# Mixture of experts behind a vision tower: choosing experts from raw logits in two parts, dispatching in fp32, and computing the gates beside the experts

### Which function is being tuned?

```python
h = tok_tower(x)                                      # (128 images, 16 windows, C=256), plus one class row each
h = concat([cls_tok, h], axis=1)                      # 18 rows an image
n = layernorm(h);  s = n @ n.T                        # per image, 18 x 18
h = h + softmax(s, axis=1) @ n
h = h + ffn(layernorm(h))

def ffn(x):                                           # per image: T=18 rows, E=16 experts, K=2
    cap = int(K * max(1, T / E))                      # 2 places per expert and image
    gate_probs = softmax(x @ w_router)                # (18, 16)
    top_k_probs, ei = top_k(gate_probs, 2)            # ties: the lowest expert
    pos = place of the row in its expert's queue (all first choices, then all second); pos >= cap is dropped
    buf[ei, pos] = x                                  # (E, cap, C): dispatch
    o = (silu(buf @ w_gate) * (buf @ w_fc)) @ w_proj  # H = 128
    return sum_k top_k_probs[k] * o[ei[k], pos[k]]    # combine
```

### What was edited?

- The experts are chosen from the raw logits (before they are multiplied by 1/std, which is positive and the same for all experts of a row). The choice is made in two parts, tiles 0 to 13 and tiles 14 to 18 (`RANKED`). The steps of part 0 stand between the last `add`s of attention on VectorE; the steps of part 1 and the second lot's 1/std alternate with the `pick`s of dispatch (`settled_beside`: one `pick` every third wait).
- 1/std is computed for tiles 0 to 15 and for 16 to 18 in two calls instead of one.
- The counts of earlier rows (`rank`) are made in two parts, the second after the dispatch of tile 9, in PSUM banks 6 and 7.
- Dispatch multiplies the fp32 rows by an fp32 `disp`, one fp32 matmul for each half of the channels instead of two in fp32r. The rounding on ScalarE and the subtraction on GpSimd are gone. `disp` has 4 buffers instead of 2.
- GpSimd normalizes tiles 2, 5, 8, 11 and 17, ScalarE the other 14.
- Softmax: VectorE's steps to the exponent come after the last `pick`, ScalarE's Exp after its last move of dispatch, and the remaining gate steps on VectorE after the product of expert 1.

```diff
-EARLY_NORMALS = 14
+DISPS = 4
-LO_SLOTS = 8
-        n_lo = sb("n_lo", [P, LO_SLOTS, C], F32R)
-        n_hi = sb("n_hi", [P, NT, C], F32R)
-        disp = sb("disp", [P, 2, E, TI, CAP], F32R)
+        disp = sb("disp", [P, DISPS, E, TI, CAP])
-        n_made, hi_rounded, rows_split = sem("n_made"), sem("hi_rounded"), sem("rows_split")
+        n_made, pool_n_made = sem("n_made"), sem("pool_n_made")
+        ln2_done, gate_max, hot_made = sem("ln2_done"), sem("gate_max"), sem("hot_made")
@@ -321,9 +319,12 @@
         def class_images(lot):
             return GI * GROUPS[lot][0], GI * len(GROUPS[lot])
 
-        LN2_DONE = len(LOTS) * (2 + NR + 1) + NT + 7 + (NT - LATE) + 2 + NR
-        GATE_MAX = LN2_DONE + 3
-        HOT_DONE = GATE_MAX + 3 + 5 + 1 + 5
+
+        RANKED = (range(0, LATE - 2), range(LATE - 2, NT))
+        RANK_AT, LATE_NORMALS = 9, 13
+        POOL_NORMALS = (2, 5, 8, 11, 17)
+        ACT_NORMALS = tuple(t for t in range(NT) if t not in POOL_NORMALS)
+        ACT_AHEAD = 6
 
         def lot_of(t):
             return next(i for i, lot in enumerate(LOTS) if t in lot)
@@ -519,12 +520,13 @@
             for t in LOTS[1]:
                 weight_rows(t)
 
-            for t in range(NT):
-                pool.wait_ge(hi_rounded, t + 1)
-                if t >= LO_SLOTS:
-                    pool.wait_ge(disp_done, t - LO_SLOTS + 1)
-                pool.tensor_tensor(n_lo[0:R, t % LO_SLOTS, :], n_rows[0:R, t, 0:C], n_hi[0:R, t, :].bitcast(F32),
-                                   ALU.subtract).then_inc(rows_split, 1)
+            def normal2(t):
+                pool.wait_ge(ln2_done, lot_of(t) + 1)
+                pool.tensor_scalar(n_rows[0:R, t, 0:C], h_rows[0:R, t, 0:C], row_mv[0:R, t, 0:1], row_rstd[0:R, t:t + 1],
+                                   ALU.subtract, ALU.mult).then_inc(pool_n_made, 1)
+
+            for t in POOL_NORMALS:
+                normal2(t)
 
         @block.scalar
         def _(act):
@@ -765,24 +767,30 @@
                 rows_move(t)
             for t in LOTS[1]:
                 weigh(t)
-            act.wait_ge(p2v, GATE_MAX)
-            act.activation(gt1[0:R, :, :], gt1[0:R, :, :], ACT.Exp).then_inc(gate_exp, 1)
+
             def normal2(t):
-
-                if t < NT:
-                    act.activation(n_rows[0:R, t, 0:C], h_rows[0:R, t, 0:C], ACT.Identity, bias=row_shift[0:R, t:t + 1],
-                                   scale=row_rstd[0:R, t:t + 1]).then_inc(n_made, 1)
-                if 1 <= t <= NT:
-                    act.wait_ge(n_made, t)
-                    act.activation(n_hi[0:R, t - 1, :], n_rows[0:R, t - 1, 0:C], ACT.Copy).then_inc(hi_rounded, 1)
-
-            for t in range(EARLY_NORMALS):
-                normal2(t)
-            for t in range(NT):
+                act.activation(n_rows[0:R, t, 0:C], h_rows[0:R, t, 0:C], ACT.Identity, bias=row_shift[0:R, t:t + 1],
+                               scale=row_rstd[0:R, t:t + 1]).then_inc(n_made, 1)
+
+            def dispatched(t):
                 act.wait_ge(disp_done, t + 1)
                 act.activation(xb[:, :, t, :, :], ps[:, t % 4, 0:2 * ES].rearrange("p (m e s) -> p m e s", m=2, e=E),
                                ACT.Copy).then_inc(disp_moved, 1)
-                normal2(t + EARLY_NORMALS)
+
+            early = [t for t in ACT_NORMALS if t < LATE]
+            act.wait_ge(ln2_done, 1)
+            for t in early[:ACT_AHEAD]:
+                normal2(t)
+            for t in range(NT):
+                dispatched(t)
+                if t + ACT_AHEAD < len(early):
+                    normal2(early[t + ACT_AHEAD])
+                if t == LATE_NORMALS:
+                    act.wait_ge(ln2_done, 2)
+                    for late in ACT_NORMALS[len(early):]:
+                        normal2(late)
+            act.wait_ge(gate_max, 1)
+            act.activation(gt1[0:R, :, :], gt1[0:R, :, :], ACT.Exp).then_inc(gate_exp, 1)
 
             def silu(e):
                 act.wait_ge(up_done, e + 1)
@@ -1233,23 +1241,32 @@
             for t in LOTS[1]:
                 mix(t)
 
-            pe.wait_ge(p2v, HOT_DONE)
-            pe.matmul(ps[0:R, 4, 0:NT * E], earlier_r[0:R, :], hot[0:R, 0, :, :], start=True, stop=True)
-            pe.matmul(ps[0:R, 5, 0:NT * E], same_seq_r[0:R, :], hot[0:R, 0, :, :], start=True, stop=False)
-            pe.matmul(ps[0:R, 5, 0:NT * E], earlier_r[0:R, :], hot[0:R, 1, :, :], start=False, stop=True)\
-                .then_inc(ranked, 1)
-            for t in range(NT):
-                pe.wait_ge(rows_split, t + 1)
+            def rank(lot):
+                lo, hi = RANKED[lot][0], RANKED[lot][-1] + 1
+                pe.wait_ge(hot_made, lot + 1)
+                pe.matmul(ps[0:R, 6, lo * E:hi * E], earlier_r[0:R, :], hot[0:R, 0, lo:hi, :], start=True, stop=True)
+                pe.matmul(ps[0:R, 7, lo * E:hi * E], same_seq_r[0:R, :], hot[0:R, 0, lo:hi, :], start=True, stop=False)
+                pe.matmul(ps[0:R, 7, lo * E:hi * E], earlier_r[0:R, :], hot[0:R, 1, lo:hi, :], start=False, stop=True)\
+                    .then_inc(ranked, 1)
+
+            def dispatch(t):
+                if t in POOL_NORMALS:
+                    pe.wait_ge(pool_n_made, POOL_NORMALS.index(t) + 1)
+                else:
+                    pe.wait_ge(n_made, ACT_NORMALS.index(t) + 1)
                 pe.wait_ge(disp_made, t + 1)
                 if t >= 4:
                     pe.wait_ge(disp_moved, t - 3)
                 for m in range(2):
-                    for n, first_part in ((n_hi[0:R, t, P * m:P * m + P], True),
-                                          (n_lo[0:R, t % LO_SLOTS, P * m:P * m + P], False)):
-                        last = pe.matmul(ps[:, t % 4, ES * m:ES * m + ES], n, disp[0:R, t % 2, :, :, :],
-                                         start=first_part, stop=not first_part)
+                    last = pe.matmul(ps[:, t % 4, ES * m:ES * m + ES], n_rows[0:R, t, P * m:P * m + P],
+                                     disp[0:R, t % DISPS, :, :, :], start=True, stop=True)
                 last.then_inc(disp_done, 1)
 
+            rank(0)
+            for t in range(NT):
+                dispatch(t)
+                if t == RANK_AT:
+                    rank(1)
 
             def up(e):
                 if e == 0:
@@ -1711,15 +1728,19 @@
             def settled():
                 dve.wait_ge(p2v, n2)
 
-            def find_rstd(tiles, mean, variance_):
+            def find_rstd(tiles, mean, variance_, settled=settled, done=None):
                 lo, hi = tiles[0], tiles[-1] + 1
                 settled()
                 step(dve.tensor_scalar(row_var[0:R, lo:hi], variance_, EPS, None, ALU.add))
                 settled()
                 rsqrt(step, settled, row_var[0:R, lo:hi], row_rstd[0:R, lo:hi], hi - lo)
                 settled()
-                step(dve.scalar_tensor_tensor(out=row_shift[0:R, lo:hi], in0=mean, scalar=-1.0,
-                                              in1=row_rstd[0:R, lo:hi], op0=ALU.mult, op1=ALU.mult))
+                shift = dve.scalar_tensor_tensor(out=row_shift[0:R, lo:hi], in0=mean, scalar=-1.0,
+                                                 in1=row_rstd[0:R, lo:hi], op0=ALU.mult, op1=ALU.mult)
+                if done is None:
+                    step(shift)
+                else:
+                    shift.then_inc(done, 1)
 
             def row_stats(t):
                 step(dve.bn_stats(stat6[0:R, t, :], h_rows[0:R, t, 0:C]))
@@ -1800,97 +1821,151 @@
                 if i >= 3:
                     add(i - 3)
                 beside_early(i)
+            tk = take[0:R, :, :].rearrange("p (t e) s -> p t e s", t=NT)
+            gi = give[0:R, :, :].rearrange("p (t e) s -> p t e s", t=NT)
+            first_hot, second_hot = hot[0:R, 0, :, :].bitcast(F32), hot[0:R, 1, :, :].bitcast(F32)
+            lg = logit[0:R, :, :]
+            by_seq = own_seq[0:R, :].unsqueeze(1).unsqueeze(3).broadcast_to([R, E, TI, CAP])
+
+            def per_slot(dst, src, t, slot, made_sem):
+                dve.tensor_tensor(dst[0:R, slot, :, :, :],
+                                  src[0:R, E * t:E * t + E, :].unsqueeze(2).broadcast_to([R, E, TI, CAP]),
+                                  by_seq, ALU.mult).then_inc(made_sem, 1)
+
+            def pick(t):
+                if t >= DISPS:
+                    dve.wait_ge(disp_done, t - DISPS + 1)
+                per_slot(disp, take, t, t % DISPS, disp_made)
+
+            def part(lot):
+                lo, hi = RANKED[lot][0], RANKED[lot][-1] + 1
+                left = h_rows[0:R, lo:hi, CW:HW]
+
+                def wide(col):
+                    return col.unsqueeze(2).broadcast_to([R, hi - lo, E])
+
+                return left, gt1[0:R, lo:hi, :], gt2[0:R, lo:hi, :], gate_col[0:R, lo:hi], wide, lo, hi
+
+            def peak(lot, k, settled=settled):
+
+
+                left, g1, g2, col, wide, lo, hi = part(lot)
+                left = left if k == 0 else g1
```

(141 more changed lines are left out.)

### What did one profiled run look like?

How to read it: one execution, slowest core, us unless ns; L and a number is a source line. 1 busy time by engine, 2 the same in 40 slices (tenths; PEclk the granted TensorE clock), 3 DMA queues, 4 the chain that set the end, 5 groups by cost and what they waited for, 6 DMA issues and landing times.

```text
span 742.4 us, 15843 instructions
## 1 busy us (share of the span) xinstructions
PE 670.8 (90%) x5229; PEld 621.7 (84%) x5229; DVE 490.4 (66%) x1590; ACT 382.3 (52%) x793; POOL 294.0 (40%) x217
## 2 busy tenths in 40 slices
PE   2888899999999999999999999999998576189998
PEld 2778799999999999999999999999987455078877
DVE  3585676858677685868668586866776467851156
ACT  2354555555556555555655555565343454673443
POOL 2002644654546564453656445365300344340000
PEclk9799999999999999999999999999999998689999
DMA  9854072442516244251715335170022007400012
GB/s 251 246 163 126 1 205 69 134 124 75 156 42 198 55 143 118 80 143 55 198 39 158 101 97 137 61 198 9 1 74 56 21 16 209 132 1 1 0 48 81
DMA packets 56649, 74.67 MB, mean 101 GB/s; under 512 B 5203, under 2 KB 54055, under 8 KB 56615
## 3 DMA queue, kind: packets, MB, share of 16 engines
q1 hardware_dynamic: 55239, 72.80, 34.9%
q10 hardware_dynamic: 1376, 1.42, 0.7%
HBM read 69.34 MB, written 4.85 MB: 100 GB/s over the span
## 4 chain that ended last, share of the span: by engine, by line
PE 83%; DVE 10%; ACT 2%; DMA 2%; issue 1%; POOL 1%; ACTq 0%; DVEq 0%; POOLq 0%; SPq 0%
PE ps L824 30%; PE ps L983 9%; PE ps L1013 9%; PE ps L975 5%; PE ps L1262 4%; PE ps L865 3%; PE ps L889 2%; PE ps L1305 2%; PE ps L850 2%; PE ps L878 2%; PE ps L1274 2%; PE ps L1180 2%; PE ps L900 2%; PE ps L1286 1%; DMA w_conv<-in_conv_w 1%
## 5 line engine op out<-in xcount | busy, mean ns | idle before, releaser
L467 POOL TENSOR_TENSOR x_lo<-x_raw,x_hi 128x1512 fp32r<-128x1512 f32 (+1 forms) x43 | 149.9, 3486 | 264.9 <-DVE patch L1514 107.3
L824 PE MATMUL ps<-x_hi,w_hi 128*128 128x378 f32 (+1 forms) x564 | 177.7, 359 | 6.2 <-DVE x_hi L1368 3.3
L824 PE MATMUL ps<-x_lo,w_hi 128*128 128x378 f32 (+1 forms) x376 | 129.4, 344 | 0.0
L824 PE MATMUL ps<-x_hi,w_lo 128*128 128x378 f32 (+1 forms) x376 | 129.2, 344 | 0.0
L824 PEld LDWEIGHTS ps<-x_hi,w_hi 128*128 128x128 f32 x564 | 104.5, 192 | 8.5 <-DVE x_hi L1368 3.9
L1610 DVE BATCH_NORM_STATS2 stats<-tok 126x6 f32<-126x256 f32 x160 | 63.1, 420 | 50.5 <-ACT tok L619 50.5
L983 PE MATMUL ps<-qk,pe_t 128*126 128x112 f32 x640 | 82.4, 271 | 0.0
L1013 PE MATMUL ps<-spread,tok 126*128 126x112 f32 (+1 forms) x640 | 77.7, 276 | 2.8 <-DVE spread L1668 2.8
L1013 PEld LDWEIGHTS ps<-spread,tok 126*128 126x128 f32 x640 | 73.8, 192 | 5.8 <-DVE spread L1668 5.6
L983 PEld LDWEIGHTS ps<-qk,pe_t 128*126 128x126 f32 x640 | 76.7, 190 | 0.0
L563 ACT ACTIVATE pe_t<-ps 128x378 f32<-128x378 f32 (+1 forms) x96 | 46.2, 482 | 59.0 <-PE ps L824 59.0
(11 more groups left out here) (295 smaller groups left out, 1219.7 us busy)
## 6 DMA issues: line engine op xcount, KB each, us to landing
x_raw<-in_x SPq DMA_DIRECT2D x32, 756.0 KB
x_raw<-in_x SPq DMA_DIRECT2D x16, 792.0 KB
x_raw<-in_x SPq DMA_DIRECT2D x64, 94.5 KB
x_raw<-in_x SPq DMA_DIRECT2D x32, 112.2 KB
x_raw<-in_x SPq DMA_DIRECT2D x32, 99.0 KB
h_rows<-tower_rows SPq DMA_DIRECT2D x18, 127.0 KB
out_rows<-y_rows SPq DMA_DIRECT2D x18, 126.0 KB
tower_rows<-patch SPq DMA_DIRECT2D x16, 129.0 KB
```

The lines of the kernel that those rows point to most:

```text
L467: pool.tensor_tensor(x_lo[:, 0:KFULL, c:c + n], x_raw[:, 0:KFULL, c:c + n], x_hi[:, 0:KFULL, c:c + n].bitcast(F32), ALU.subtract).then_inc ...
L824: mm = pe.matmul(ps[:, m, 0:w], wt[:, k, P * m:P * m + P], xt[:, k, c:c + w], start=(i == 0), stop=(i == NPR - 1))
```

### How long did it take before?

| | |
|---|---|
| three executions | 744.98, 749.4, 747.39 us |
| the profiled execution | 743.89 us, span 742.4 us |
| busy: TensorE / VectorE / ScalarE / GpSimd | 670.8 / 490.4 / 382.3 / 294.0 us |
| TensorE's mean granted clock over the span | 0.968 |
| last `add` of attention begins (VectorE, L1752) | 632.21 us |
| last hot map (VectorE, L1853) begins | 645.71 us |
| first dispatch matmul (TensorE, L1249) begins | 650.82 us |
| first expert matmul (TensorE, L1262) begins | 665.88 us |
| experts end, combine begins | about 709.5 us |

### What was expected?

VectorE working alone between attention's last add and the experts was the bound; dispatch would start 11.6 us earlier but last longer, experts begin near 658.9 instead of 665.9 us, 7.0 us gained: 740.4 us, range 736.0 to 745.5.

### What happened to the run time?

Run time went down by 1.1%.

| | before | after |
|---|---|---|
| median of the timed executions | 746.48 us (4: 744.98 to 749.4) | 737.01 us (4: 734.3 to 739.06) |
| ratio | | 0.9885, 95% interval 0.9848 to 0.9922 |
| span of the profiled execution | 742.4 us | 737.3 us |
| first step of 1/std for attention's late lot (VectorE) | 617.04 us | 622.17 us |
| first dispatch matmul | 650.82 us | 643.14 us |

The change made the kernel faster by 1.15%, about 8.6 us (746.48 x 0.0115); the two medians of the table lie 9.5 us apart. The two profiled executions differ by only 5.1 us, because the one of after came 5.1 us later to the place where the touched code begins. Nothing ahead of it was changed, and the same step lay at 617.0 to 622.2 us in the profiles of the six kernels of this study. So the traces are compared by the stretch from that step to the first expert matmul: it is 10.2 us shorter.

What follows compares the result with a forecast made beforehand.

Steps and rivals of the forecast that it cites:

- Part 0's choice hides in VectorE's idle time: Before attention's last adds: part 0's first choice fits VectorE's 2.40 us idle stretch before 625.10 us.
- Dispatch begins at 639.2 us: After 1/std near 636.5 us, take and the first pick let dispatch begin near 639.2 us, 11.6 us earlier.
- the second choice, put down with 2 us: Among attention's last adds on VectorE: part 0's second choice adds about 2 us.
- VectorE paces dispatch with rounds of 1.15 us: In dispatch: nine VectorE rounds of three small steps and a pick, about 1.15 us each, slower than TensorE.
- The forecast's rounds to 652.6 us: In dispatch: VectorE's nine rounds end at 652.6 us, then six tiles at 0.75 us, experts near 658.9 us.
- The price of an fp32 tile: Dispatch on TensorE: two matmuls of 224 columns need 0.75 us at full clock, 1.5 us at half clock.
- The gate steps after expert 1 cost nothing: Beside the experts: the moved gate steps (3.4 us) fit VectorE's idle time and slack; experts keep their length.
- Dispatch before is paced by GpSimd's subtraction: Old dispatch, 15.1 us: paced first by TensorE at half clock, then by GpSimd's subtraction at 0.78 us plus handover.
- The way to a slower kernel: Dispatch stays at half clock, 28.5 us, experts from about 668.5 us, kernel 750 us; chance of slower 0.07.

### Why was the prediction right, and where its terms were off?

The forecast was 740.4 us, 7.0 us less; 737.01 us was measured, and about 8.6 us less by the ratio (0.9885, interval 0.9848 to 0.9922). "The stretch" is the time from the first step of 1/std for attention's late lot to the first expert matmul; a "pick" is VectorE's step that makes `disp` for one tile.

**The main cause is the early start of dispatch.** In the kernel before, VectorE did the statistics, softmax and choice of experts for all tiles behind the last add of attention, with TensorE idle, and dispatch began 33.8 us after the first step of 1/std for the late lot. In the changed kernel it began 21.0 us after it, 12.8 us sooner, and the work from dispatch to the experts grew from 15.1 to 17.7 us: 10.2 us gained in the traces. Two more kernels split this sum. With only the softmax moved beside the experts, on the kernel before, the stretch up to the experts fell from 48.8 to 45.1 us and the kernel took 741.32 us (ratio 0.9948). With fp32 dispatch, GpSimd's share and 1/std in two calls added, but the choice still made once for all tiles, the stretch was 47.5 us and the kernel took 743.73 us (0.9979). Dispatch began as early in both (30.0 and 30.1 us into the stretch), so it is the new dispatch, with all that belongs to it, that costs 2.4 us there. The choice in two parts then brings the stretch to 38.6 us. So 3.8 us less for the softmax, 2.4 us more for dispatch, 8.8 us less for the two parts.

**"Part 0's choice hides in VectorE's idle time" was right.** The forecast put the first choice into the 2.4 us in which VectorE waited for attention's product. The trace after has the five steps there, and the next add begins 8.05 us into the stretch, against 8.06 us before.

**"Dispatch begins at 639.2 us" was 1.2 us too late.** That is 22.2 us into the stretch; 21.0 us was measured. 1/std for the first lot was ready at 18.2 us instead of the 19.5 us forecast, since the second choice, put down with 2 us, delayed nothing: the add of tile 16 behind it began 13.48 us into the stretch, against 13.49 us before. From there to the first dispatch matmul it took 2.7 us, as forecast.

**"VectorE paces dispatch with rounds of 1.15 us" was wrong, and is the largest error.** I had added up three small steps, their waits and a pick. In the trace the eight picks of tiles 4 to 11 begin at 645.84 to 652.12 us, 0.90 us apart on average: 1.00 to 1.22 us in the first three rounds, whose steps are those of the second choice, and 0.75 to 0.77 us in the four rounds among the steps of 1/std. A pick starts before the small step ahead of it has ended:

```profile
650.58 0.38 DVE L1831 TENSOR_TENSOR disp<-take,own_seq 126x224 f32<-126x224 f32 x1
650.89 0.15 DVE L1338 TENSOR_TENSOR newton<-row_rstd 126x3 f32<-126x3 f32 x1
651.08 0.16 DVE L1340 SCALAR_TENSOR_TENSOR newton<-newton,row_var 126x3 f32<-126x3 f32 x1
651.27 0.16 DVE L1342 SCALAR_TENSOR_TENSOR row_rstd<-newton,row_rstd 126x3 f32<-126x3 f32 x1
651.35 0.38 DVE L1831 TENSOR_TENSOR disp<-take,own_seq 126x224 f32<-126x224 f32 x1
```

The round beginning at 650.58 us lasts 0.77 us. The pick of tile 12 ended 11.3 us into dispatch, 13.4 us was forecast. TensorE, at 1.5 us a tile until its clock rose, was the pacer, with 9.61 us for ten tiles and 7.09 us for nine; behind tile 0 only tile 12 began right after its pick (0.10 us), the others found theirs ready. From dispatch to the experts it took 17.7 us where 19.7 us was forecast. (The forecast's rounds to 652.6 us, seven tiles at 0.75 us and a last move of 0.7 us, as measured, come to 658.6 us; 658.9 us was written.) The two terms, 1.2 and 2.0 us, make up the difference between the forecast 7.0 and the 10.2 us of the traces. The price of an fp32 tile was sized right, 0.75 us forecast and 0.79 us measured at full clock. The Trainium skill's page "FP8 and Floating Point Precision", section "TensorE Precision Notes", says that true fp32 takes four passes through the array. The trace agrees: by that rule four expert matmuls of 266 columns take 4 x 4 x 266 / 2.4 GHz = 1.77 us at clock 1.00 (an estimate), and 1.79 us was measured.

**"The gate steps after expert 1 cost nothing" was right.** VectorE does them from 665.44 to 668.64 us, between the products of experts 1 and 2. VectorE's product for expert 2 comes at 668.67 us and ends 0.7 us before TensorE is free for the down projection that needs it, and from the first expert matmul to the end both profiles take 76.5 us.

**"Dispatch before is paced by GpSimd's subtraction" was a wrong reading, without effect on the sum.** The chain of the kernel before names the subtraction, but tile 9's low part was ready five microseconds before its first matmul. Tiles 8 to 10 waited for ScalarE's move of the product four tiles earlier (the matmul begins 0.14 us behind it), five others for their pick, and the first six ran at half clock.

**The way to a slower kernel, half clock throughout dispatch because TensorE keeps waiting for picks, did not come true in the changed kernel, but another kernel shows it.** The changed kernel's TensorE was at 1.2 GHz in the window of 643.1 to 645.0 us and at 2.4 GHz from 648 us, and its tiles followed without a gap. With the old split into rounded and remaining parts put back into the new order, TensorE began nine of the first thirteen tiles 0.10 to 0.15 us behind the end of their pick, stood still between tiles and stayed at 1.2 GHz until after 660 us. The kernel took 742.83 us (ratio 0.9956), slower than the changed kernel, but not slower than the one before. The picks were late because VectorE's steps stretched beside GpSimd's subtractions, eight steps by 3.25 us in all. The Trainium skill's page "TensorE: Matmul & The Clock Gate", section "What's actually happening", calls the throttled state the default one that activity releases. These two traces agree with that.

**So the fp32 dispatch has two prices.** In the late, one-part order it costs 2.4 us: there TensorE is busy for 16.68 of 16.70 us, while of the old dispatch's subtractions eight of 19 were done before it began. In the early order it saves 4.3 us (stretch 38.6 instead of 43.0 us), where the old one's subtractions run while VectorE makes its picks and the second choice. GpSimd's normalizing of five tiles is worth nothing that can be measured: with all 19 on ScalarE the kernel took 735.29 us, ratio 0.9872 (0.9832 to 0.9912).

What stays open: the timed gains, 8.6 us for the whole change, are a little less than the 10.2 us of the single traces; the interval of the ratio (5.8 to 11.3 us) holds both. For the old dispatch in the new order, the late picks, ScalarE's load (20.98 of 21.40 us busy, so it would have been the next limit) and the low clock came together, and no run set them apart.

### What carries over to other kernels?

Where one engine works through a serial decision while TensorE idles, see which part of it needs only data that are already there, and put those steps into that engine's waits one stage earlier: here five steps fitted into a 2.4 us wait without moving the next add. Preparation that cost little beside a serial stage can land on the path once that stage is gone, so a cheaper format has to be judged together with the new order (2.4 us dearer in one, 4.3 us cheaper in the other). When sizing interleaved small steps on one engine, take start-to-start distances from the trace instead of adding durations and waits. Where the chain of waits names an engine, compare when its result for that tile was ready: here the result of the engine named was three to five microseconds old.

### What did the runs show of the hardware?

VectorE's multiply by `rank_w` (126 x 304, two inputs in SBUF) took 0.47 or 0.48 us while GpSimd was idle and 0.80 us while it subtracted. In the kernel with only the softmax moved, GpSimd's eight subtractions ran from 638.87 to 645.4 us:

```profile
638.40 0.47 DVE L1838 TENSOR_TENSOR gt<-gt,rank_w 126x304 f32<-126x304 f32 x1
...
641.80 0.80 DVE L1838 TENSOR_TENSOR gt<-gt,rank_w 126x304 f32<-126x304 f32 x1
```

The multiply that starts before them takes 0.47 us, the one among them 0.80 us; so did `strike` (0.79 us). In the kernel before three such steps stood on the path, about 1 us in all. Not every step is longer: the comparison with `gate_col` that began at 641.30 us, just ahead of a subtraction, kept its 0.47 us, and that subtraction took 0.96 us, where the last two, behind VectorE's choice, took 0.73 and 0.64 us. With the old dispatch in the new order the longer step ends when the subtraction ends: a subtraction ran from 652.75 to 653.39 us and a step of 1/std from 652.78 to 653.40 us, which in the changed kernel took 0.16 us.

The Trainium skill's page "SBUF — State Buffer", section "SBUF: two separate sides", says that a VectorE instruction with two SBUF inputs and a GpSimd instruction that reads SBUF take the same port pair by an exclusive lock, held for the whole instruction. The rows agree with it in direction.
